# A fused recurrent and FP4 feed-forward layer: the first chunk's quantised weights are transposed into their bank once instead of twice

## The chip, the cores and the metric

The kernel runs on one core of one Trainium2 chip. The metric is the device time of one execution in microseconds (us), the median of several runs. The engines that matter are TensorE (PE: matrix products and transposes; its weight loads are listed apart as PEld), VectorE (DVE), ScalarE (ACT), GpSimd (POOL) and SyncE (SP, which only issues transfers here). Every engine runs its own program in order; they meet through semaphores.

## The reference

The input x is 16 sequences of 512 tokens with 256 features. Cut to what matters, with xn the layer-normed input:

```python
xn  = layernorm(x)
# branch 1
a   = causal_dwconv(rmsnorm(xn)) + xn            # 3 taps, then a 256x256 product
b   = min_gru(rmsnorm(a)) + a                    # a scan over the tokens
s   = ff2(gelu(ff1(rmsnorm(b)))) + b             # 256 -> 1024 -> 256
# branch 2, weights and activations quantised to FP4 in blocks of 16
h   = silu(q(xn) @ q(w_gate).T) * (q(xn) @ q(w_up).T)   # 256 -> 704
f   = q(h) @ q(w_down).T                                # 704 -> 256
out = x + s * silu(f)
```

Here q() scales each block of 16 numbers by its largest magnitude over 6, rounds to the FP4 grid and scales back. The weights of branch 2 come unquantised and are quantised in the kernel.

## The kernel before, in words

The 16 sequences are 16 chunks of 512 tokens, four token tiles each. One pass through the kernel is first() for chunk 0, then body(c) for chunks 1 to 15, then tail(). All four compute engines have these three functions, and the order of the work on each is written out by hand in them; there is no scheduler. body(c) overlaps chunk c's gate and up products and its recurrence with chunk c-1's second feed-forward product.

Every product is done in three terms from a high part (the value cast to the reduced type that PE multiplies fast, fp32r) and a low part (what the cast left out): high by high, high by low, low by high. Line 1074 issues these three, so nearly all PE work has that line.

The weights need high and low parts as well, and first() makes them while chunk 0 runs. For the quantised weights this goes through PSUM. gate and up weights come in six pieces p = 0 to 5 (five of two row tiles, the last of one); the down weight in two pieces e = 0 and 1. For each piece:

1. VectorE quantises it into hq (line 384, wq_ready).
2. PE `weight(p)` transposes hq into a bank of w_ps: `weight_columns` at line 1240, four transposes, two for the last piece. For the down weight `down_weight(e)` calls `down_columns`, line 1267, six transposes.
3. ScalarE `weight_high` casts the bank to gu_hi (line 924, wqhi_ready); `down_high` to dn_hi (line 936, dnhi_ready).
4. PE `weight_rest(p)` transposes hq into the same bank a second time, without closing the accumulation, and adds minus the high part to it with the negated identity (line 1252, two products; line 1278 in `down_rest`). minus_ident lies in hqt_lo, so the rows name it hqt_lo.
5. ScalarE `weight_low` copies what is left, the low part, to gu_lo (line 931); `down_low` to dn_lo (line 940). VectorE's next writes of hq wait for the product of step 4 (wqm_done).

The weights that are not quantised take no transposes; their low parts come from `remainder(i)` on PE (lines 1224 and 1225) and `weight_remainder(i)` on ScalarE (line 918). In PE's first() these pieces stand among chunk 0's own products: weight_rest(0) ahead of the recurrence's products gru(0, 0) and gru(0, 1); weight_rest(1) and weight_rest(2) behind them, with remainders between; weight_rest(3) to weight_rest(5) between the products of ff1; down_rest(0) and down_rest(1) between the gate and up products.

Of the kernel before, what the change touches and what calls it, by code (L numbers as in the profile page):

```python
# [59 lines left out]
def mixed_recurrent_kernel(nc, x, columns, pw_t, gru_t, w1_t, w2_t, w_gate, w_up, w_down, identity, out):  # L60
    B, L, D = x.shape
    T = L // P
    KD = D // P
# [4 lines left out]
    KI = -(-NI // P)  # L68
# [7 lines left out]
    with ctx:  # L76
# [12 lines left out]
        def sem(name):  # L89
            return ctx.enter_context(nc.semaphore(name))  # L90
# [78 lines left out]
        minus_ident = hqt_lo[:, 0, :]  # L169
# [20 lines left out]
        wqt_done = sem("wqt_done")  # L190
# [54 lines left out]
        hqt_done = sem("hqt_done")  # L245
# [37 lines left out]
        def weight_places(p, dst):  # L283

            bank = w_ps[:, 2 + p % 2, :].rearrange("p (k t n) -> p k t n", k=KD, t=2)
            places = []
            for t in range(min(2, WT - 2 * p)):
                r = 2 * p + t
                if r < 2 * NFULL:
                    at = r // NFULL * NI + r % NFULL * P  # L290
                    places.append((dst[:, :, at:at + P], bank[:, :, t, :]))
                else:
                    for u in range(2):
                        at = u * NI + NFULL * P
                        places.append((dst[:, :, at:at + LAST], bank[:, :, t, u * LAST:(u + 1) * LAST]))
            return places
# [767 lines left out]
        def _(pe):  # L1064
            M = nc.tensor
# [162 lines left out]
            def weight(p):  # L1228

                pe.wait_ge(wq_ready, p + 1)  # L1230
                pe.wait_ge(*((wqlo_ready, p - 1) if p >= 2 else (rest_ready, p + 1)))
                weight_columns(p, True).then_inc(wqt_done, 1)

            def weight_columns(p, alone):

                tiles = min(2, WT - 2 * p)
                for k in range(KD):
                    for t in range(tiles):
                        at = (2 * k + t) * P
                        last = M.matmul(w_ps[:, 2 + p % 2, at:at + P],  # L1240
                                        hq[:, p % 2, t * D + k * P:t * D + (k + 1) * P], ident[:],
                                        is_transpose=True, start=at == 0,
                                        stop=alone and k == KD - 1 and t == tiles - 1)
                return last

            def weight_rest(p):

                pe.wait_ge(wqhi_ready, p + 1)
                weight_columns(p, False)
                places = weight_places(p, gu_hi)  # L1250
                for i, (hi, bank) in enumerate(places):
                    last = M.matmul(bank, minus_ident, hi, start=False, stop=i == len(places) - 1)
                last.then_inc(wqm_done, 1)

            def down_weight(e):

                pe.wait_ge(wq_ready, NFULL + 2 + e)
                if e == 0:
                    pe.wait_ge(wqlo_ready, NFULL + 1)
                else:  # L1260
                    pe.wait_ge(dnlo_ready, e)
                down_columns(e, True).then_inc(hqt_done, 1)

            def down_columns(e, alone):

                for k in range(KI):
                    last = M.matmul(w_ps[:, 2 + k // 4, k % 4 * P:(k % 4 + 1) * P], hq[:, e, k * P:(k + 1) * P],
                                    ident[:], is_transpose=True, start=k % 4 == 0,
                                    stop=alone and (k % 4 == 3 or k == KI - 1))
                return last  # L1270

            def down_rest(e):

                pe.wait_ge(dnhi_ready, e + 1)
                down_columns(e, False)
                for k in (0, 4):
                    n = min(4, KI - k)
                    last = M.matmul(hqt_ps[:, k:k + n, :], minus_ident, dn_hi[:, k:k + n, e * P:(e + 1) * P],
                                    start=False, stop=True)
                last.then_inc(dnm_done, 1)  # L1280

            def first():
# [8 lines left out]
                pointwise(0)  # L1291
                front_xq(0)
                weight(0)
                sum_squares(0, gu_ps[:, 0, 1, :], (ld_const, 32))
                keep_busy(8, gu_ps[:, 0, 0, :])
                spread_scale(0, w_ps[:, 1, :], (x1_ready, KD))
                weight(1)
                weight_rest(0)
                remainder(2, (x1_ready, KD))
                pe.wait_ge(rest_ready, KD)  # L1300
                gru(0, 0)
                gru(0, 1)
                weight_rest(1)
                remainder(3, (xs_ready, KD))
                weight(2)
                weight_rest(2)
                for i in (4, 5, 6):
                    remainder(i, (rest_ready, i - 1))
# [16 lines left out]
                weight_rest(5)  # L1325
                ff1(0, (6, 7))
                down_weight(0)
                pe.wait_ge(wqlo_ready, NFULL + 1)
                gate_up(0, 0, 0)
                down_rest(0)  # L1330
                gate_up(0, 0, 1)
                gate_up(0, 1, 0)
                down_weight(1)
                gate_up(0, 1, 1)
                down_rest(1)
                front_xc(1)
                for t in range(2, T):
# [116 lines left out]
```

## Time and profile before

| | |
|---|---|
| timed runs | 1051.51 us median of 3 (1051.37 to 1051.97) |
| the profiled execution, its own time | 1053.21 us |
| the profiled execution, span of its instructions | 1051.4 us |
| PE busy | 1031.5 us (98%) |
| DVE busy | 973.5 us (93%) |
| ACT busy | 627.7 us (60%) |
| POOL busy | 123.5 us (12%) |

Times inside the trace count from the start of the span. Rows of a view that is in order of time give the start, then the duration, both in us. An entry in square brackets is idle time of that engine just before, and what ended it. A matmul's record ends when its last column is through, so a row's end overlaps the start of the next; the distance between two starts is what an instruction costs PE in a stream.

### The profile page before, as it was taken

The page shows a single profiled execution, that of the slowest core. Times are in us where ns is not written, and L with a number is a line of the kernel's source. Part 1 is how long each engine was busy: PE and PEld are TensorE (multiplying, and loading weights), DVE is VectorE, ACT ScalarE, POOL GpSimd, SP SyncE. Part 2 cuts the span into 40 slices and gives each one's busy share as a digit, 9 for nine tenths or more (in the row PEclk, how much of TensorE's full clock was granted, in tenths as well). Part 3 has the DMA queues.
Part 4 walks back from the last instruction along what each step waited for, and adds up shares of the span by engine and source line. Part 5 has one row for each costly group of instructions (what it writes and reads, how often), then busy time and mean ns, then how long its engine had stood idle before and what let it go on. Part 6 is the DMA issues. An engine that isn't in the chain of part 4 may idle for free.

```text
span 1051.4 us, 18362 instructions
## 1 busy us (share of the span) xinstructions
PE 1031.5 (98%) x6836; PEld 960.0 (91%) x6836; DVE 973.5 (93%) x1883; ACT 627.7 (60%) x1010; POOL 123.5 (12%) x116
## 2 busy tenths in 40 slices
PE   6899999999999999999999999999999999999998
PEld 5589989999899999989999998999989999998998
DVE  7889999999999999999999999999999999999886
ACT  5766374565746557484655848456574745657452
POOL 1110211011011100111110011111101110111000
PEclk9999999999999999999999999999999999999999
DMA  7000020010102001020100102001010200101002
GB/s 255 1 21 1 1 61 1 22 41 19 44 1 61 2 22 41 2 61 1 35 27 21 41 1 61 1 22 41 22 41 1 62 1 22 41 1 41 1 2 60
DMA packets 29382, 31.45 MB, mean 30 GB/s; under 512 B 1136, under 2 KB 28528, under 8 KB 29296
## 3 DMA queue, kind: packets, MB, share of 16 engines
q1 hardware_dynamic: 28192, 29.17, 9.0%
q8 instruction: 55, 0.90, 0.4%
q10 hardware_dynamic: 1104, 1.13, 0.3%
q14 instruction: 31, 0.25, 0.1%
HBM read 21.90 MB, written 8.39 MB: 29 GB/s over the span
## 4 chain that ended last, share of the span: by engine, by line
PE 93%; DVE 4%; ACT 1%; issue 1%; DMA 1%; POOL 0%; ACTq 0%; DVEq 0%
PE gu_ps L1074 49%; PE w_ps L1074 30%; PE w_ps L1148 4%; PE w_ps L1097 1%; PE w_ps L1086 1%; PE gu_ps L1086 1%; PE w_ps L1197 1%; PE gu_ps L1140 1%; PE w_ps L1160 1%; PE gu_ps L1132 1%; PE w_ps L1159 1%; PE w_ps L1132 1%; PE w_ps L1140 1%; DMA ident<-identity_dram 1%; PE w_ps L1224 0%
## 5 line engine op out<-in xcount | busy, mean ns | idle before, releaser
L1074 PE MATMUL gu_ps<-gu_hi,xq_hi 128*128 128x352 f32 x512 | 167.8, 328 | 0.2 <-ACT act L896 0.2
L1074 PE MATMUL gu_ps<-gu_lo,xq_hi 128*128 128x352 f32 x512 | 165.7, 324 | 0.0
L1074 PE MATMUL gu_ps<-gu_hi,xq_lo 128*128 128x352 f32 x512 | 165.4, 323 | 0.0
L1074 PE MATMUL w_ps<-w_hi,act_hi 128*128 128x256 f32 x480 | 138.8, 289 | 0.2 <-DVE act_lo L488 0.2
L1074 PE MATMUL w_ps<-w_hi,act_lo 128*128 128x256 f32 x480 | 135.2, 282 | 0.0
L1074 PE MATMUL w_ps<-w_lo,act_hi 128*128 128x256 f32 x480 | 134.9, 281 | 0.0
L753 POOL TENSOR_TENSOR inv_rms<-ss_row,neg_half 128x4 f32<-128x4 f32 x32 | 36.2, 1130 | 682.6 <-DVE ss_row L511 682.6
L1074 PE MATMUL gu_ps<-xs_hi,w_hi 128*128 128x512 f32 x256 | 101.7, 397 | 0.0
L1074 PE MATMUL gu_ps<-xs_hi,w_lo 128*128 128x512 f32 x256 | 101.4, 396 | 0.0
L1074 PE MATMUL gu_ps<-xs_lo,w_hi 128*128 128x512 f32 x256 | 101.4, 396 | 0.0
L1074 PEld LDWEIGHTS gu_ps<-gu_hi,xq_hi 128*128 128x128 f32 x512 | 96.2, 188 | 0.5 <-issue 0.4
L1074 PEld LDWEIGHTS gu_ps<-gu_lo,xq_hi 128*128 128x128 f32 x512 | 96.3, 188 | 0.0
L1074 PEld LDWEIGHTS gu_ps<-gu_hi,xq_lo 128*128 128x128 f32 x512 | 96.0, 187 | 0.0
L1074 PE MATMUL w_ps<-dn_hi,hqt_hi 128*128 128x256 f32 x320 | 91.6, 286 | 0.2 <-DVE hqt_hi L498 0.2
L1074 PEld LDWEIGHTS w_ps<-w_hi,act_hi 128*128 128x128 f32 x480 | 90.4, 188 | 0.4 <-issue 0.4
L1074 PEld LDWEIGHTS w_ps<-w_lo,act_hi 128*128 128x128 f32 x480 | 90.5, 189 | 0.0
L1074 PEld LDWEIGHTS w_ps<-w_hi,act_lo 128*128 128x128 f32 x480 | 90.3, 188 | 0.0
L866 ACT CAST hqt_hi<-w_ps 128x768 fp32r<-128x768 f32 x64 | 51.5, 804 | 64.9 <-PE w_ps L1148 64.1
L1074 PE MATMUL w_ps<-dn_hi,hqt_lo 128*128 128x256 f32 x320 | 90.2, 282 | 0.0
L1074 PE MATMUL w_ps<-dn_lo,hqt_hi 128*128 128x256 f32 x320 | 89.9, 281 | 0.0
L896 ACT ACTIVATE act<-gu_ps,cols 128x512 f32<-128x512 f32 x128 | 85.1, 689 | 4.1 <-PE gu_ps L1074 3.9
L488 DVE TENSOR_TENSOR act_lo<-act,act_hi 128x512 fp32r<-128x512 f32 x128 | 82.3, 684 | 0.9 <-ACT act_hi L861 0.9
(156 smaller groups left out, 2692.5 us busy)
## 6 DMA issues: line engine op xcount, KB each, us to landing
x_res<-x_dram SPq DMA_DIRECT2D x16, 512.0 KB, 4.7
x_in<-x_dram SPq DMA_DIRECT2D x15, 512.0 KB, 3.9
out_dram<-o SPq DMA_DIRECT2D x15, 512.0 KB, 3.2
act<-w_t_dram SPq DMA_DIRECT2D x1, 1024.0 KB, 11.6
w_f<-w_t_dram SPq DMA_DIRECT2D x1, 1024.0 KB, 14.1
w_f<-w_down_dram SPq DMA_DIRECT2D x1, 704.0 KB, 9.7
hid<-w_gate_dram SPq DMA_DIRECT2D x1, 640.0 KB, 5.9
hid<-w_up_dram SPq DMA_DIRECT2D x1, 640.0 KB, 8.2
```

The costliest lines, as they stand in the source:

```text
L488: V.tensor_tensor(act_lo[:, j, :], act1[:, j, :], act_hi[:, j, :].bitcast(F32), ALU.subtract).then_inc(actlo_ready, 1)
L753: nc.gpsimd.tensor_tensor(inv_rms[:], ss_row[:], neg_half[:], ALU.pow).then_inc(inv_ready, 1)
L866: A.copy(hqt_hi[:], hqt_ps).then_inc(hqthi_ready, 1)
L896: A.activation(act1[:, j, :], ff1_bank(j), ACT.Gelu, bias=b1c[:, j:j + 1]).then_inc(gelu_ready, 1)
L1074: done = M.matmul(psum, l, r, start=first and i == 0, stop=last and i == len(terms) - 1)
L1086: last = M.transpose(bank[:, t * P:(t + 1) * P], src[:, t, k * P:(k + 1) * P], ident[:])
L1097: M.matmul(w_ps[:, e, t * P:(t + 1) * P], xn[:, t, e * P:(e + 1) * P], ident[:], is_transpose=True, start=t == 0, stop=False)
L1132: last = M.transpose(bank[:, t * P:(t + 1) * P], sqs[:, t * P:(t + 1) * P], ident[:])
L1140: last = M.transpose(bank[:, t * P:(t + 1) * P], inv_rms[:, t:t + 1].to_broadcast([P, P]), ident[:])
L1148: last = M.transpose(w_ps[:, 2 + k // 4, k % 4 * P:(k % 4 + 1) * P], hq[:, t % 2, k * P:(k + 1) * P], ident[:])
L1159: M.matmul(bank[:, 0:D], hqt_hi[:, NFULL, :], dn_lo[:, NFULL, :], start=False, stop=False)
L1160: M.matmul(bank[:, 0:D], hqt_hi[:, NFULL, :], dn_hi[:, NFULL, :], start=False, stop=True).then_inc(dn_done, 1)
```

## The change

weight_rest and down_rest no longer call weight_columns and down_columns: the second set of transposes is gone. The first set now always closes its accumulation (the parameter `alone` is dropped), and the product with the negated identity starts on the bank as it stands there, with the note to the compiler's group check that it opens no group. The waits are the ones that stood there before.

```diff
-                weight_columns(p, True).then_inc(wqt_done, 1)
-
-            def weight_columns(p, alone):
+                weight_columns(p).then_inc(wqt_done, 1)
+
+            def weight_columns(p):
...
-                                        stop=alone and k == KD - 1 and t == tiles - 1)
+                                        stop=k == KD - 1 and t == tiles - 1)
...
                 pe.wait_ge(wqhi_ready, p + 1)
-                weight_columns(p, False)
                 places = weight_places(p, gu_hi)
                 for i, (hi, bank) in enumerate(places):
-                    last = M.matmul(bank, minus_ident, hi, start=False, stop=i == len(places) - 1)
+                    last = M.matmul(bank, minus_ident, hi, start=False, stop=i == len(places) - 1,
+                                    skip_group_check=True)
...
-                down_columns(e, True).then_inc(hqt_done, 1)
-
-            def down_columns(e, alone):
+                down_columns(e).then_inc(hqt_done, 1)
+
+            def down_columns(e):
...
-                                     stop=alone and (k % 4 == 3 or k == KI - 1))
+                                     stop=k % 4 == 3 or k == KI - 1)
...
                 pe.wait_ge(dnhi_ready, e + 1)
-                down_columns(e, False)
                 for k in (0, 4):
                     n = min(4, KI - k)
                     last = M.matmul(hqt_ps[:, k:k + n, :], minus_ident, dn_hi[:, k:k + n, e * P:(e + 1) * P],
-                                    start=False, stop=True)
+                                    start=False, stop=True, skip_group_check=True)
```

The removed instructions are 5 x 4 + 2 transposes of line 1240 and 2 x 6 of line 1267, 34 in all. The programs of the other engines are the same as before.

The first place is on PE behind the recurrence's products of chunk 0, where weight_rest(1), remainder(3), weight(2) and weight_rest(2) follow each other. Before and changed, each apart:

```order
L1074 MATMUL gu_ps<-xs_hi,gru_lo 128x512
L1240 MATMUL w_ps<-ident,hq 128x128 x4
L1252 MATMUL w_ps<-gu_hi,hqt_lo 128x2x128 x2
L1224 MATMUL w_ps<-act,ident 128x512
L1225 MATMUL w_ps<-w_hi,hqt_lo 128x512
L1240 MATMUL w_ps<-ident,hq 128x128 x8
L1252 MATMUL w_ps<-gu_hi,hqt_lo 128x2x128 x2
```

```order
L1074 MATMUL gu_ps<-xs_hi,gru_lo 128x512
L1251 MATMUL w_ps<-gu_hi,hqt_lo 128x2x128 x2
L1224 MATMUL w_ps<-act,ident 128x512
L1225 MATMUL w_ps<-w_hi,hqt_lo 128x512
L1240 MATMUL w_ps<-ident,hq 128x128 x4
L1251 MATMUL w_ps<-gu_hi,hqt_lo 128x2x128 x2
```

The four transposes ahead of the first line 1252 are gone, and of the eight behind the remainder the four of weight(2) are left (line 1252 is line 1251 in the changed file).

The second place is on PE among chunk 0's gate and up products, at down_rest(0); before and changed:

```order
L1074 MATMUL gu_ps<-gu_hi,xq_lo 128x352
L1267 MATMUL w_ps<-ident,hq 128x128 x6
L1278 MATMUL w_ps<-dn_hi,hqt_lo 128x512
L1278 MATMUL w_ps<-dn_hi,hqt_lo 128x256
L1074 MATMUL gu_ps<-gu_hi,xq_hi 128x352
```

```order
L1074 MATMUL gu_ps<-gu_hi,xq_hi 128x352
L1074 MATMUL gu_ps<-gu_lo,xq_hi 128x352
L1074 MATMUL gu_ps<-gu_hi,xq_lo 128x352
L1277 MATMUL w_ps<-dn_hi,hqt_lo 128x512
L1277 MATMUL w_ps<-dn_hi,hqt_lo 128x256
```

The six transposes between the gate products and the two products with the negated identity are gone; the same happens at down_rest(1), in front of chunk 1's first transposes.

## Rows read from the trace of the kernel before

**Rows 1.** The page, busy us, share of the span and instructions of each engine.

```profile
PE 1031.5 (98%) x6836; PEld 960.0 (91%) x6836; DVE 973.5 (93%) x1883; ACT 627.7 (60%) x1010; POOL 123.5 (12%) x116
```

**Rows 2.** Waits of PE, whole span: who for whom, us, times, longest.

```profile
PE w_ps L1240 <- DVE hq L384: 2.0, 1, 2.0
PE gu_ps L1074 <- DVE xs_lo L525: 1.5, 1, 1.5
...
PE gu_ps L1132 <- DVE xs L504: 1.3, 2, 1.1
```

**Rows 3.** Waits of PE from 60 to 180 us.

```profile
PE gu_ps L1132 <- DVE xs L504: 1.1, 1, 1.1
PE gu_ps L1074 <- ACT act L896: 0.2, 1, 0.2
```

**Rows 4.** Chain that ended last, in order of time: start, us, what.

```profile
32.80 5.81 PE gu_ps L1074 x24
...
57.40 0.44 PE w_ps L1240 x4
...
64.96 0.22 PE w_ps L1240 x2
...
78.69 0.66 PE w_ps L1267 x6
...
110.96 0.67 PE w_ps L1148 x6
111.65 0.81 ACT hqt_hi L866
...
132.68 0.70 DVE xs L504
133.43 0.66 PE gu_ps L1132 x4
```

**Rows 5.** Timeline, 38 to 45 us: start, us, engine, line, operation.

```profile
38.45 0.60 PE L1240 MATMUL w_ps<-ident,hq 128*128 128x128 f32 x4
...
38.80 0.48 PE L1252 MATMUL w_ps<-gu_hi,hqt_lo 128*128 128x256 f32 x2
...
39.55 0.19 PEld L1225 LDWEIGHTS w_ps<-w_hi,hqt_lo 128*128 128x128 f32 x1 [0.24 <-issue]
...
41.60 0.66 PE L1240 MATMUL w_ps<-ident,hq 128*128 128x128 f32 x4 [0.79 <-ACT gu_hi L924]
...
42.01 0.48 PE L1252 MATMUL w_ps<-gu_hi,hqt_lo 128*128 128x256 f32 x2
...
42.51 0.69 DVE L539 TENSOR_TENSOR x<-xs,x 128x512 f32<-128x512 f32 x1
...
44.10 0.63 ACT L841 ACTIVATE xs<-x 128x512 f32<-128x512 f32 x1
```

**Rows 6.** Timeline, 53 to 77 us, PE and DVE.

```profile
53.18 0.63 PE L1074 MATMUL gu_ps<-xs_hi,w_hi 128*128 128x512 f32 x1
...
57.23 0.60 PE L1240 MATMUL w_ps<-ident,hq 128*128 128x128 f32 x4
...
57.59 0.48 PE L1252 MATMUL w_ps<-gu_hi,hqt_lo 128*128 128x256 f32 x2
...
58.11 0.42 DVE L384 SCALAR_TENSOR_TENSOR hq<-q_e,q_scale 128x256 f32<-128x256 bf16 x1 [0.28 <-PE w_ps L1252]
...
71.06 0.82 PE L1267 MATMUL w_ps<-ident,hq 128*128 128x128 f32 x6
...
71.63 0.60 PE L1278 MATMUL w_ps<-dn_hi,hqt_lo 128*128 128x512 f32 x2
...
74.28 0.89 DVE L472 TENSOR_TENSOR hid<-sl,gu_ps 128x704 f32<-128x704 f32 x1
...
76.52 0.41 PE L1074 MATMUL gu_ps<-gu_hi,xq_hi 128*128 128x352 f32 x1
```

**Rows 7.** Window 54 to 55: length; PE, PEld, DVE, ACT, POOL busy; granted clock; DMA.

```profile
54.00:55.00 1.00, 1.00 (x4) 0.77 (x3) 0.93 (x3) 0.56 (x3) 0.00 (x0) 0.50 0.00 0
```

## The prediction, made before the changed kernel ran

> **What bounds the kernel now.** I read the page's totals first, then PE's waits, then the chain in order of time, and last the timeline of chunk 0, where all edits lie. The totals say that PE is the bound: busy for 1031.5 of 1051.4 us, VectorE close behind with 973.5 [rows 1]. The waits say where PE is not the bound: its larger waits all fall in chunk 0, and from 60 us on only one is left above 0.2 us, the 1.1 us for VectorE's sum of squares [rows 2, 3]. The chain shows when that is: it ends at 133.43 us [rows 4]. Behind it PE runs without a wait worth naming, so the end of the kernel stands at a fixed distance from that point. The question is thus how much earlier PE's transpose at 133.43 us can start, and that is not simply how much work PE loses: a wait for VectorE stands right before it.
>
> Going back from there, the chain is VectorE's as far as 111.65 us, where ScalarE copies hqt_hi after PE's six transposes at 110.96 us, and from there back to the products at 53.18 us it is PE's [rows 4, 6]. What PE gains before 111 us thus arrives at 133.43 us, provided that no other engine becomes late on the way.
>
> **The change part by part.** 34 transposes go, all on PE. A transpose costs PE what lies between two starts: four of them 57.59 - 57.23 = 0.36 us, six 71.63 - 71.06 = 0.57 us [rows 6]. Counted by ends, as the chain does, the same sets are 0.44 and 0.66 us, the two of the last piece 0.22 us [rows 4]. The difference of some 0.08 us a set is a small gap behind the transposes that may go with them or stay. I keep both as the ends for each term.
>
> The Trainium skill, "TensorE: Matmul & The Clock Gate", section "Back-to-back issue gap", gives about 81 ns for a matmul of 128 columns in a stream of loads and matmuls. The 30 transposes that I count below would be worth 2.4 us by that, an estimate. The trace has 90 to 110 ns for its transposes in f32 (0.36 by four to 0.66 by six), and I go by the trace.
>
> weight_rest(0), four transposes: nothing. They lie ahead of the recurrence's products, which wait 1.5 us for VectorE's xs_lo [rows 2]; that low part hangs on ScalarE's casts, which no edit touches. The wait becomes some 0.4 us longer. A loss here is possible only through the clock (a rival below).
>
> weight_rest(1) and weight_rest(2), four each: in series, 0.76 us. The first four stand from 38.45 to 38.80 us, directly behind the recurrence's last product; without them remainder(3) and weight(2) start 0.35 us earlier, and ScalarE's cast of piece 2, for which PE waits until 41.60 us, comes as much earlier since it is queued behind that remainder's copy. The second four cost 42.01 - 41.60 = 0.41 us behind that wait [rows 5]. Together 0.76, by ends 0.88. The gain runs on through the copies of remainders to ScalarE's squares at 44.10 us, from there to VectorE, POOL's power, the scaled rows and the next quantised piece. Its cap: the squares also need VectorE's x, ready at 42.51 + 0.69 = 43.20 us, so they can move by at most 0.90 us. 0.76 fits. Everything behind, PE's wait of 2.0 us included, moves by that amount and keeps its shape.
>
> weight_rest(3), (4) and (5): 0.36, 0.36 and 0.18 us (half a set of four), by ends 0.44, 0.44 and 0.22. PE is the bound here, ScalarE's gelus follow it with idle time, and the casts that PE waits for come earlier with it.
>
> down_rest(0) and (1), six each: 0.57 twice, by ends 0.66 twice. PE is the bound here as well.
>
> The sum is 0.76 + 0.90 + 1.14 = 2.8 us by starts and 0.88 + 1.10 + 1.32 = 3.3 us by ends. I take 3.0.
>
> **What could be late next.** The narrow place is gate_up(0, 1, 1), whose first product stands at 76.52 us and needs VectorE's product hid of the tile before, done at 74.28 + 0.89 = 75.17 us: room of 1.35 us [rows 6]. By then PE has gained 0.76 + 0.90 + 0.57 = 2.23 us. VectorE has gained 0.76 us with the stage before, and the 0.28 us for which it waits at 58.11 us for the product of weight_rest(3), 1.04 us in all; its work in between is one unbroken queue. Needed are 2.23 - 1.35 = 0.88 us, there are 1.04. So the room shrinks to some 0.2 us and just holds. Afterwards VectorE's products of chunk 0 wait for PE's gate and up results again, so it follows PE, and into 111 us all engines come shifted alike. No wait is added, no transfer is touched, and the other queues keep their order.
>
> The profiled execution took 1053.21 us for a span of 1051.4; the timed runs have a median of 1051.51. I subtract the same 3.0 us from each: a span of 1048.4, and a median of 1051.51 - 3.0 = 1048.5 us.
>
> **The rivals.** Measuring this kernel can tell about 0.2%, 2.1 us, from no change, and 3.0 us is 0.28%; so what takes a third of the gain decides the verdict.
>
> First rival: VectorE caps the gain. In the trace PE ran at the lower clock level after its 2.0 us wait: the window from 54 to 55 us has a granted clock of 0.50, 1.2 GHz [rows 7], and the twelve products from 53.18 to 57.23 us took 4.05 us, where 24 such products took 5.81 us at full clock, so 2.9 for twelve [rows 4, 6]. This costs PE some 1.15 us and gives VectorE that much lead. If the timed runs don't have this stretch, the narrow place is tight already before the change: PE comes to it at 76.52 - 1.15 = 75.37 us, VectorE at 75.17 - 0.28 = 74.89 (its wait at 58.11 is gone then). With the change VectorE comes at 74.89 - 0.76 = 74.13 and PE waits for it; the gain there is 75.37 - 74.13 = 1.24 us, and down_rest(1) behind it adds 0.57: 1.8 us, 1049.7. For it speaks that the profiled execution is 1.7 us longer than the timed ones, against it that profiling alone may make that difference. The Trainium skill, "Perfetto Trace Analysis", section "Optimization Strategies", says the same in general: where the matmul engine idles for others, it is those that have to be made faster. By that rule the trace agrees at weight_rest(0), whose transposes lie in front of a wait of 1.5 us. If the stretch stands in the runs before and vanishes after, the cap allows 0.2 us more than my 3.0, and that counts as the forecast.
>
> Second rival, slower: the clock falls in a second place. Without weight_rest(0)'s transposes PE's wait ahead of the recurrence's products grows from 1.5 to about 1.9 us, nearly the 2.0 us after which the clock fell at 52 us [rows 2, 7]. At the lower level a product costs 4.05 / 12 = 0.34 us as a mean over that stretch instead of 0.24 [rows 4, 6]; one more such stretch costs 1.15 us and leaves a gain of 1.9: 1049.6. Inside the stretch the granted clock is half, so a product costs about 0.24 us more; from 13 slow products on (3.0 / 0.24) the kernel is slower, and if all 24 ran so, it would lose 24 x 0.24 = 5.8 us: 1054.3. Against it: before the change the wait of 1.5 us left the clock alone, and the one slow stretch of the trace held fewer than twelve products.
>
> Third rival: the change saves less than it says. The product with the negated identity now follows a wait and a weight load without transposes to cover them. The product of remainder(3), which follows a wait too, has such a gap of 0.24 us ahead of its load [rows 5]. One at each of the seven places on the path, two thirds of a set of four, would take 1.7 us: a gain of 1.3, 1050.2. Against it: the transposes that now go stood behind the same waits, and at 57.23 us they follow the products without one [rows 6].
>
> **How the numbers follow.** Forecast, 2.7 to 3.4 us less: 0.60. First rival 0.25, no measurable change. Second rival 0.08, half of it slower by over 0.2%, half within. Third 0.07, within. So faster 0.60, within 0.2% 0.36, slower 0.04. The range reaches from the largest gain by ends with a little for the runs' own spread, 1051.51 - 3.6 = 1047.9, to just past the third rival, 1050.5.
>
> **What would show it.** In the profile of the changed kernel: 34 fewer matmuls on PE. The first product of the recurrence at the same 32.8 us with a wait of about 1.9 us before it. ScalarE's squares at 43.35 instead of 44.10 us. PE's wait for VectorE's hq still near 2.0 us, ended at 50.5 us. No wait of VectorE at weight_rest(3). gate_up(0, 1, 1) without a wait above 0.1 us, at 74.3 us. PE's transpose at 130.4 instead of 133.43 us with the same wait of 1.1 us before it. I am wrong if that wait grows by what PE gained, if a wait for hid appears at gate_up(0, 1, 1), or if the granted clock falls near 33 us.

## The result, and the profile after

The changed kernel is faster, but by half of what was forecast: 1051.14 us against 1052.69 us, medians of 20 executions each, ratio 0.9985 with a 95% interval of 0.9979 to 0.9991. That is 1.6 us less (0.9 to 2.2), not 3.0, and below the 0.2% that I had counted as a clear change. The median stands outside my range; the kernel before, measured beside it, also came out 1.2 us above the 1051.51 that I had subtracted from.

In either kernel the executions fall into groups by the mean granted clock of PE: some have 1.0, others 0.998, which in each trace with that clock is one stretch at the lower level (1.2 GHz) somewhere. Of 94 executions of the kernel before that ran beside my experiments, in three sets, 41 had a clock of 1.0 and took 1050.8 to 1052.1 us (medians 1051.8 to 1051.9), 53 had 0.998 and took 1052.4 to 1053.9 us (medians 1053.0 to 1053.5). The three timed runs ahead of the prediction (1051.4 to 1052.0) lie where the first group lies, and the profiled execution, 1053.21 us with a slow stretch in its trace [rows 7], belonged to the second.

The profiled execution of the changed kernel belongs to the first: 1049.90 us, a span of 1048.1, no slow stretch. The page's totals (busy us, share, instructions) show the 34 matmuls gone and nothing else, the counterpart of [rows 1]:

```profile
PE 1026.8 (98%) x6802; PEld 955.6 (91%) x6802; DVE 972.9 (93%) x1883; ACT 627.6 (60%) x1010; POOL 123.5 (12%) x116
```

PE's waits over the whole span (us, times, longest) are the counterpart of [rows 2, 3]:

```profile
PE gu_ps L1080 <- DMA ident<-identity_dram: 8.1, 1, 8.1
PE w_ps L1240 <- DVE hq L384: 2.0, 1, 2.0
PE gu_ps L1074 <- DVE xs_lo L525: 1.9, 1, 1.9
PE gu_ps L1074 <- DVE hid L472: 1.4, 1, 1.4
PE gu_ps L1132 <- DVE xs L504: 1.3, 2, 1.1
```

The wait for hq is the same, the one for xs_lo grew from 1.5 to 1.9 us as the transposes in front of it went, and the one for hid is new: 1.4 us in the narrow place. (The first, for the identity, is the start of the kernel; it lay between 7.5 and 8.7 us over all profiles, and may be most of the spread inside a group.)

The timeline of the changed kernel (start, us, engine, line, operation, idle before it) shows the places of [rows 5, 6]:

```profile
38.30 0.41 PE L1251 MATMUL w_ps<-gu_hi,hqt_lo 128*128 128x256 f32 x2
...
41.02 0.51 PE L1251 MATMUL w_ps<-gu_hi,hqt_lo 128*128 128x256 f32 x2 [0.79 <-ACT gu_hi L924]
...
43.13 0.63 ACT L841 ACTIVATE xs<-x 128x512 f32<-128x512 f32 x1
...
50.30 0.66 PE L1240 MATMUL w_ps<-ident,hq 128*128 128x128 f32 x4 [1.98 <-DVE hq L384]
...
54.66 0.40 PE L1251 MATMUL w_ps<-gu_hi,hqt_lo 128*128 128x256 f32 x2
...
56.94 0.43 DVE L384 SCALAR_TENSOR_TENSOR hq<-q_e,q_scale 128x256 f32<-128x256 bf16 x1
...
67.40 0.51 PE L1277 MATMUL w_ps<-dn_hi,hqt_lo 128*128 128x512 f32 x2
...
72.89 0.88 DVE L472 TENSOR_TENSOR hid<-sl,gu_ps 128x704 f32<-128x704 f32 x1
...
73.83 0.43 PE L1074 MATMUL gu_ps<-gu_hi,xq_hi 128*128 128x352 f32 x1 [1.39 <-DVE hid L472]
```

This execution started 0.15 us earlier (the recurrence's first product at 32.65 instead of 32.80 us). Up to 50.30 us the saving is 51.29 - 50.30 - 0.15 = 0.84 us. VectorE has no wait any more at 56.94 us. PE came to the narrow place at 73.83 - 1.39 = 72.44 us, 4.1 us earlier than before the change, partly by its own saving and partly because there was no slow stretch; VectorE finished hid only 1.39 us earlier. The chain (start, us, what) has PE's transpose behind it at

```profile
130.12 0.66 PE gu_ps L1132 x4
```

instead of 133.43 [rows 4], and from there on nothing differs: 918.0 us are left in either. These 3.3 us between the two traces look like the forecast, but that is luck: one trace has a slow stretch and the other none, and the stretch is worth about half of the difference, as the experiments below show.

### The profile page after: what moved, and what is told of

Same layout as the page of the kernel before. It is cut to its first block, busy times and chain, and to the rows that moved or that the text cites. A ratio compares the mean times of both kernels' runs of the same rounds, so it can differ in the third digit from the quotient of the medians.

```text
span 1048.1 us, 18294 instructions
## 1 busy us (share of the span) xinstructions
PE 1026.8 (98%) x6802; PEld 955.6 (91%) x6802; DVE 972.9 (93%) x1883; ACT 627.6 (60%) x1010; POOL 123.5 (12%) x116
## 4 chain that ended last, share of the span: by engine, by line
PE 91%; DVE 6%; ACT 1%; issue 1%; DMA 1%; POOL 0%; ACTq 0%; DVEq 0%
PE gu_ps L1074 47%; PE w_ps L1074 30%; PE w_ps L1148 4%; PE w_ps L1086 1%; PE w_ps L1097 1%; PE gu_ps L1086 1%; PE w_ps L1197 1%; DVE q_amax L356 1%; PE gu_ps L1140 1%; PE w_ps L1160 1%; PE gu_ps L1132 1%; PE w_ps L1159 1%; DVE q_y L370 1%; PE w_ps L1132 1%; PE w_ps L1140 1%
## 5 line engine op out<-in xcount | busy, mean ns | idle before, releaser
L872 ACT ACTIVATE g<-w_ps 128x256 f32<-128x256 f32 x64 | 24.6, 384 | 98.2 <-PE w_ps L1160 98.0
```

The costliest lines, as they stand in the source:

```text
L872: A.activation(g[:, t, :], bank[:, 0:D], ACT.Silu).then_inc(g_ready, 1)
```

## The experiments

Two theories for the missing half. First, VectorE caps the gain at the wait for hid (my first rival). Second, the clock now falls in another place, in the recurrence (my second rival; theory A below, while theory B leaves the stretch at its old place near 52 us), since the changed kernel had executions near 1051.5 us as well as near 1050 us. Times below are medians, with lowest and highest.

**The changed kernel once more**, unedited, for another trace.

> The changed kernel once more, for a second trace and more single times. The 20 timed executions fall into two groups: near 1050.1 us where the mean granted clock is 1.0, and mostly near 1051.5 us where it is 0.998. Theory A (clock ahead of the recurrence): the upper group has its stretch at the lower clock level in the recurrence's 24 products that start at 32.65 us, behind PE's wait that grew from 1.5 to 1.9 us; a profile with clock 0.998 then shows a granted clock near 0.5 between 32 and 37 us and the products' line longer than 5.8 us by 1.2 to 1.6. Theory B (clock at the same place as before the change): the stretch lies behind the wait of 2.0 us, near 51 to 55 us; a profile with clock 0.998 shows it there, and the 1.39 us for which PE waits for hid in the profile with clock 1.0 becomes shorter by what the stretch costs.

1050.04 us (1049.27 to 1051.83), ratio 0.9982 (0.9973 to 0.9991); the kernel before had a median of 1052.41 us beside it. The profiled execution took 1051.83 us with a clock of 0.998. Its windows (length; PE, PEld, DVE, ACT, POOL busy; granted clock; DMA) and PE's rows at the recurrence:

```profile
32.00:34.00 2.00, 0.91 (x4) 0.81 (x5) 2.00 (x7) 1.98 (x7) 0.00 (x0) 1.00 0.00 0
34.00:36.00 2.00, 2.00 (x8) 1.52 (x7) 1.88 (x4) 1.99 (x3) 0.00 (x0) 0.62 0.02 4
36.00:38.00 2.00, 2.00 (x7) 1.57 (x6) 0.69 (x1) 0.69 (x2) 0.00 (x0) 0.52 0.00 0
38.00:40.00 2.00, 2.00 (x10) 1.65 (x9) 1.88 (x3) 0.91 (x3) 0.00 (x0) 1.00 0.00 0
...
52.00:54.00 2.00, 1.71 (x8) 1.19 (x9) 2.00 (x4) 0.29 (x1) 0.00 (x0) 1.00 0.00 0
```

```profile
33.09 0.47 PE L1074 MATMUL gu_ps<-xs_hi,gru_hi 128*128 128x512 f32 x1 [1.89 <-DVE xs_lo L525]
33.40 0.39 PE L1074 MATMUL gu_ps<-xs_lo,gru_hi 128*128 128x512 f32 x1
...
40.29 0.40 PE L1251 MATMUL w_ps<-gu_hi,hqt_lo 128*128 128x256 f32 x2
```

The clock fell in the recurrence, some 1.3 us after a wait of 1.89 us, and not near 52 us, where it had fallen in the trace of before. This is theory A. The 24 products took 40.29 - 33.09 = 7.20 us, against 38.30 - 32.65 = 5.65 us in the other profile: the stretch costs 1.55 us. Nothing covers the loss: the wait for hid was 1.4 us here too, and the span 2.0 us longer than in the other profile, of which 0.44 us are a later start.

**Waits filled, first attempt.** Matmuls of the identity, which feed nothing, put into the two waits of PE (12 and 14 in the changed kernel, shown here; 9 and 14 in the kernel before; after_first_gap has the first 12 alone):

```diff
                 remainder(2, (x1_ready, KD))
+                keep_busy(12, gu_ps[:, 0, 0, :])
...
                 spread_scale(1, gu_ps[:, 0, 1, :], (cand_ready, 1))
+                keep_busy(14, gu_ps[:, 0, 0, :])
```

> The kernel before, with 9 matmuls of the identity that feed nothing put on PE behind remainder(2) (the wait ahead of the recurrence) and 14 behind the spreading of the second scale (the wait of 2.0 us). They fit into the waits: nine at 0.12 us are 1.1 of 1.5 us, fourteen 1.6 of 2.0 us. Every theory: the clock stays at its full level, all executions fall into the kernel's lower group, 1051.3 us, and the upper group near 1053.2 us is gone. If the two groups remain, the waits are not where the clock is lost.

> The changed kernel with both waits filled in the same way (12 and 14 matmuls). With the clock held in both kernels, the theory that VectorE caps the gain at gate_up(0, 1, 1) expects all executions near 1050.0 us, 1.2 to 1.8 us below the kernel before with filled waits, with a PE wait for hid of about 1.4 us in the profile. The theory of my forecast (PE's saved transposes all reach the end) expects 3.0 us below it, 1048.3 us, and no such wait.

> The changed kernel with only the wait ahead of the recurrence filled (12 matmuls). Theory A (the stretch that costs time lies in the recurrence): all executions near 1050.1 us, although some still have a clock of 0.998, since a stretch at 51 us is covered by the wait for hid. Theory B: the two groups remain, about 7 in 10 executions near 1051.5 us.

Measured: 1053.20 us (1052.24 to 1056.95, the highest at a clock of 0.949) for before_filled, 1050.81 (1049.91 to 1051.06) for after_filled and 1050.57 (1049.73 to 1050.91) for after_first_gap. The size was wrong, my reading of the rows being at fault: one such matmul has two records and takes 0.23 us. The fill of before_filled near 50 us shows it:

```profile
49.44 3.29 PE L1080 MATMUL gu_ps<-ident 128*128 128x128 f32 x28
52.56 0.60 PE L1240 MATMUL w_ps<-ident,hq 128*128 128x128 f32 x4
```

The transposes behind it start 1.3 us later than in the kernel before (52.56 against 51.29), so the filled kernels can't be compared with the unfilled ones. Between themselves the two differ by 2.4 us, more than the 1.2 to 1.8 expected, and the wait for hid is 0.5 us instead of 1.4: PE's late arrival gives VectorE lead, as a slow stretch does. What holds all the same: after_first_gap has no execution above 1050.91 us, and 7 of its 11 have a clock of 0.998. In its profile the clock fell near 52 us, as in the kernel before,

```profile
50.00:52.00 2.00, 1.79 (x7) 1.22 (x8) 1.97 (x5) 0.20 (x1) 0.00 (x0) 0.87 0.00 0
52.00:54.00 2.00, 2.00 (x6) 1.59 (x5) 1.90 (x6) 1.14 (x3) 0.00 (x0) 0.50 0.00 0
```

and PE's wait for hid was gone (PE's product starts at 73.72 us, hid is done at 73.65): the slow stretch there is paid out of that wait.

**Waits filled to fit.** 5 and 7 matmuls in the kernel before, 7 and 7 in the changed one, at the same two places.

> The kernel before with 5 matmuls of the identity, which feed nothing, in the wait ahead of the recurrence and 7 in the wait of 2.0 us near 50 us. In the filled kernels one such matmul cost 0.23 us, two records, so that 9 and 14 overran the waits and put 0.3 and 1.2 us on the path; 5 and 7 are 1.2 of 1.5 and 1.6 of 2.0 us. Expected: granted clock 1.0 in every execution, and times as in the group of the kernel before that has a clock of 1.0, 1050.8 to 1052.1 us, near 1051.7. The group near 1053 us is gone.

> The changed kernel with 7 such matmuls in each of the two waits (1.6 of 1.9 and of 2.0 us). Granted clock 1.0 in every execution. Theory that VectorE caps the gain: near 1049.8 us, 1.8 us below the kernel before with held clock, PE waiting about 1.4 us for hid. Theory of the forecast: 3.0 us below it, no such wait.

Measured: 1051.63 us (1050.85 to 1052.05) and 1050.18 us (1049.44 to 1050.52). The clock was 0.999 or 1.0 in all 22 executions, and either kernel is one group. With the clock out of play the change gains 1.45 us. The narrow place in before_held shows how little room there was at full clock:

```profile
73.81 0.88 DVE L472 TENSOR_TENSOR hid<-sl,gu_ps 128x704 f32<-128x704 f32 x1
...
74.89 0.41 PE L1074 MATMUL gu_ps<-gu_hi,xq_hi 128*128 128x352 f32 x1
```

PE's product follows hid by 74.89 - (73.81 + 0.88) = 0.20 us, where the trace with the slow stretch had 1.35 us. In the changed kernel PE waits for hid (its waits, after_held):

```profile
PE gu_ps L1074 <- DVE hid L472: 1.4, 1, 1.4
...
PE w_ps L1240 <- DVE hq L384: 0.4, 1, 0.4
PE gu_ps L1074 <- DVE xs_lo L525: 0.3, 1, 0.3
```

**The transposes of weight_rest(0) put back**, alone, in the changed kernel:

```diff
                 pe.wait_ge(wqhi_ready, p + 1)
+                if p == 0:
+                    weight_columns(p, False)
```

> The changed kernel with the second set of transposes put back in weight_rest(0) alone, so that the wait ahead of the recurrence is 1.5 us again. Theory A (without those four transposes the clock falls in the recurrence, where nothing covers it): the upper group near 1051.5 us is gone, all executions lie at 1049.3 to 1050.5 us, also those with a clock of 0.998, since a slow stretch near 50 us is covered by the wait for hid. Rival: the four transposes have no part in it; the two groups stay, and the wait for hid is the same.

1050.31 us (1049.26 to 1050.56), ratio 0.9979 (0.9970 to 0.9988). The group near 1051.5 us is gone, as theory A had it, although 9 of the 11 executions have a clock of 0.998. The profiled one, 1050.39 us, has its slow stretch near 52 us, a wait of 1.5 us ahead of the recurrence and no wait for hid (done at 74.33 us, PE's product at 74.39):

```profile
32.00:34.00 2.00, 0.82 (x4) 0.72 (x5) 2.00 (x7) 1.98 (x7) 0.00 (x0) 1.00 0.00 0
...
52.00:54.00 2.00, 2.00 (x4) 0.87 (x4) 1.90 (x7) 0.00 (x0) 0.00 (x0) 0.50 0.00 0
```

The four transposes both give PE work and make the wait 0.4 us shorter, as the fills do; which of the two keeps the clock up is not shown.

**The same transposes taken out of the kernel before**, alone.

> The kernel before with only weight_rest(0)'s second transposes taken out. Nothing can be gained, since PE waits there anyway: executions with clock 1.0 stay near 1051.7 us. Theory A (the wait of 1.9 us makes the clock fall in the recurrence): the profile or part of the executions have their slow stretch between 32 and 38 us, and more executions than before lie near 1053 us (there it was 18 of 35 and 16 of 33), so that the kernel is slower on the median. Rival: no difference from the kernel before.

1053.30 us (1050.92 to 1055.03), ratio 0.9999 (0.9990 to 1.0008): the median is not slower, and the share of executions at full clock is no smaller (3 of 11, against 7 of 26 of the kernel before beside it), so this part of the expectation failed. The three executions with clock 1.0 lie at 1050.9 to 1052.2 us, as before. But two executions have 0.997 and took 1054.18 and 1055.03 us, more than any of the 94 of the kernel before (highest 1053.87), and the profile, which is the second of these, shows why. It has two slow stretches, one behind either wait:

```profile
32.00:34.00 2.00, 0.91 (x3) 0.74 (x4) 2.00 (x7) 1.98 (x7) 0.00 (x0) 0.82 0.00 0
34.00:36.00 2.00, 2.00 (x6) 1.54 (x5) 1.88 (x4) 1.18 (x2) 0.00 (x0) 0.50 0.01 4
...
54.00:56.00 2.00, 2.00 (x4) 1.00 (x3) 1.93 (x6) 0.16 (x1) 0.00 (x0) 0.50 0.00 0
```

**VectorE's product moved ahead**, in the changed kernel, without fills:

```diff
                 front_rows(1)
+                hidden(0, 0)
                 ratios = front_fp4_ratios(1)
-                hidden(0, 0)
```

> The changed kernel with one move on VectorE: the product hid of chunk 0's first tile stands ahead of the quantising of chunk 1's rows instead of behind its first half, 3.2 us of VectorE's work earlier. Theory that VectorE caps the gain there: PE's wait of 1.4 us for hid at gate_up(0, 1, 1) disappears, and executions with clock 1.0 come to 1049.8 - 1.4 = 1048.4 us; those with a slow stretch near 50 us or in the recurrence stay about 1.5 us above. Rival: another wait takes its place (the quantised rows come later, PE waits for them in front of the transposes of xq near 86 us, or for the next hid), and the time stays near 1050 us.

1051.98 us (1050.36 to 1052.63): the rival came true in its cause, though the median lies above its 1050. The wait is not gone, it moved to the next tile but one, where PE again waits for hid:

```profile
85.00 0.43 PE L1074 MATMUL gu_ps<-gu_hi,xq_hi 128*128 128x352 f32 x1 [1.33 <-DVE hid L472]
```

VectorE has a single gap, of 0.36 us, from 66 to 92 us in this kernel; another order only chooses which product comes late. Its two executions with clock 1.0 took 1050.36 and 1050.41 us, no less than the changed kernel's. The other nine have a clock of 0.996 to 0.998, in the profiled one from a stretch in the recurrence, and lie higher; where the other eight have theirs is not shown.

**VectorE relieved.** In both kernels with fitted fills, scales, ratios and rounding of chunk 1's rows are left out, so that chunk 1's branch 2 is computed from wrong quantised rows:

```diff
                 front_rows(1)
-                ratios = front_fp4_ratios(1)
                 hidden(0, 0)
-                front_fp4_values(1, fp4_round(T * NBD, ratios))
+                front_fp4_values(1, steps.base + steps.n)
```

> The kernel before with held clock (5 and 7 idle matmuls in the two waits) and 4.3 us of VectorE's work left out in chunk 0: scales, ratios and rounding of chunk 1's rows (chunk 1's branch 2 is computed from wrong quantised rows). Expected by every theory: about the time of the kernel before with held clock, 1051.6 us, since PE has no wait for VectorE there between 51 and 111 us; VectorE only idles more.

> The changed kernel with held clock (7 and 7) and the same 4.3 us of VectorE's work left out. Theory that VectorE caps the gain: with that work gone there is no wait for hid, and PE's whole saving shows, 2.8 us below the kernel before treated alike (0.76 + 0.90 + 1.14), near 1048.8 us, where with VectorE's work in place it was 1.45 us (1051.63 to 1050.18). Rival: the saving is smaller by itself, or another wait follows; the difference stays near 1.5 us.

Measured: 1051.88 us (1050.99 to 1052.11) and 1048.62 us (1048.08 to 1048.87; 5 executions). The kernel before doesn't move when VectorE is relieved (1051.63 with all its work), the changed one gains another 1.6 us, and between them lie 3.3 us: the whole saving of PE. The traces agree: the transpose behind the chain comes at 128.64 instead of 131.77 us, with a recurrence that starts 0.13 us later, 3.26 us in all. In the profile of the second there is no wait for hid.

**Only the down weight's transposes taken out** of the kernel before.

> The kernel before with only the down weight's second transposes taken out (12 of the 34). Theory that VectorE caps the gain: at clock 1.0 the first six only meet VectorE at the next wait, about 0.5 us, the second six bring 0.57: about 1.0 us, near 1050.8 us; with the slow stretch near 50 us both bring their 0.57, 1052.1 against 1053.2 us. Theory of the forecast: 1.14 us in either group.

1051.23 us (1050.83 to 1052.22), ratio 0.9989 (0.9980 to 0.9998). The four executions with clock 1.0 lie at 1050.83 to 1051.09 us, 0.8 us below the kernel before at that clock (1051.78), the seven with 0.998 at 1051.13 to 1052.22, median 1051.82, 1.7 below the kernel before at theirs (1053.48). The profile, at clock 1.0, has the beginning of the cap:

```profile
PE gu_ps L1074 <- DVE hid L472: 0.3, 1, 0.3
```

The split by clock goes the way of the cap, less at 1.0 and more at 0.998, but with four and seven executions I take only the direction from it.

## Why the prediction was wrong, point by point

**What bounds the kernel, and the terms of the sum: right, at their upper end.** The chain to the transpose at 133.43 us, the series of weight_rest(1) and (2) (0.84 us in the trace against 0.76 to 0.88), no time gained at weight_rest(0), VectorE's wait at weight_rest(3) gone: all as told. The sum of 2.8 to 3.3 us is what the two relieved kernels show, 1051.88 - 1048.62 = 3.3 us, so the small gap behind a set of transposes goes with it and counting by ends was the better price; there is no place in it for the 1.7 us of gaps that my third rival expected. For the 30 transposes on the path that is 0.11 us each. The Trainium skill's 81 ns for a matmul of 128 columns ("TensorE: Matmul & The Clock Gate", section "Back-to-back issue gap"), 2.4 us by my estimate, was too low for these transposes of f32.

**The step that failed: "I subtract the same 3.0 us from each".** The sum was made on the profiled execution, whose slow stretch near 52 us gives VectorE time to catch up, and then carried over to the median of three runs that by their times had no such stretch. The paragraph ahead of it, on the narrow place, said that "the room shrinks to some 0.2 us and just holds", which is so only with the stretch: there (after_rest0_kept) the room is 0.06 us. Without it the room is 0.20 us before the change, not 1.35, VectorE is what PE waits for, 1.4 us in the trace, and the gain with the clock held is 1.45 us. My first rival had put this at 1.8 us with a chance of 0.25; it left 75.37 - 74.89 = 0.48 us of room, since it counted the stretch in twelve products alone, 1.15 us, where PE comes to this place 1.54 us earlier without it (76.52 - 74.89, less 0.09 of start). It had named the 1.7 us between profiled and timed runs as its sign. That sign was good evidence, and I explained it away with profiling: 1053.21 us turned out to be an ordinary time for an execution with a slow stretch (medians of 1053.0 to 1053.5), with nothing left for profiling to explain.

**The second rival was under-priced.** "Before the change the wait of 1.5 us left the clock alone" was true and no protection: with 1.9 us the clock fell in the recurrence in one of two profiles of the changed kernel. 13 of its 31 executions took more than 1051.2 us, which with the transposes of weight_rest(0) in place none of 11 did. I had given this 0.08, with the right place and too small a price: 1.15 us for the stretch, 1.55 us in the profiles.

**How the parts add up to 1.6 us.** An execution of the kernel before takes about 1051.8 us at full clock, 1053.3 with the stretch near 52 us. One of the changed kernel takes about 1049.9 at full clock (11 executions), about as much to 1050.4 with the stretch near 52 us, since the wait for hid pays for it, and, in the executions that I take to have the stretch in the recurrence, 1051.3 to 1052.2 (the profiled one 1051.83). So the change gains 1.5 to 1.9 us where the clock holds, about 3 us where the stretch is at the old place (my forecast's case, seen most cleanly in after_rest0_kept: nine executions at 0.998 with a median of 1050.39, against 1053.30 for the kernel before at 0.998 beside it), and the executions with a stretch in the recurrence take a part of this back. That the shares of these cases make up the median exactly is not shown, since only profiled executions tell where the stretch was.

**The expected signs.** Found: 34 matmuls fewer, the recurrence's first product with a wait of 1.9 us, the squares at 43.13 us (43.35 told), the wait of 2.0 us for hq unchanged, no wait at weight_rest(3), 1.1 us ahead of the transpose at 130.12 us (130.4 told, met by luck as said above). Of the three signs that I would be wrong by, two came: a wait for hid, and a granted clock that falls behind 33 us in one profile. With the transposes of weight_rest(0) left in, the changed kernel is as fast (1050.31 us) as with fitted fills (1050.18), in all its executions; these two are the versions I would keep.

## What to carry to other kernels

Before a sum from one trace is put against a median, ask whether that trace is of the same kind as the timed runs: a distance between the profiled time and the timed ones, larger than their spread, and a window with a lower granted clock, are two halves of one sign. Where the engine next to the bound is busy nearly all the time, work out the lead that it has at each meeting point with and without such a stretch; here 2.6 us of saved work (PE's arrival at the narrow place in the two relieved kernels) met a lead of 0.2. And work in front of a wait is not free to remove only because it saves nothing: its removal makes the wait longer, and the clock can fall behind a wait, as it did here behind 1.9 us and, in the traces kept, not behind 1.5.

## What the runs showed of the hardware that I had not expected

The same program had a mean granted clock of 0.998, the mark of a stretch at the lower level, in 53 of 94 executions and of 1.0 in the others. The Trainium skill ("TensorE: Matmul & The Clock Gate", section "What's actually happening") says that the point at which the clock rises after a kernel's start differs from run to run. No run here shows such a rise, as every trace has a granted clock of 1.00 up to 24 us; what differed here is whether the clock fell later. The stretches followed PE waits of 1.9 to 2.0 us: of the four profiles with an unfilled wait of 1.9 us ahead of the recurrence (the changed kernel twice, only_rest0, after_hid_first) three have the stretch there, and of the eight with an unfilled wait of 2.0 us near 50 us four have one behind it. None of the three profiles with a wait of 1.5 us ahead of the recurrence has it there, and none has it behind a wait that fills had shortened to 0.3 or 0.4 us. What decides in a given execution is not shown.

A plain matmul of the identity in f32 took PE 0.23 us and two records, a transpose of the same size 0.11 us and one: fourteen of the former, planned as 1.6 us, were 3.3 us.
